# A transformer layer with FP8 attention and a routed feed-forward: its preparation split by token halves, its input rounding spread over the items, its shared expert moved

### What does this kernel compute?

```python
x = x + tanh(g_xattn) * xattn(_layernorm(x), ctx)
x = x + tanh(g_ffn) * ffn(_layernorm(x))

def xattn(h, cond):
    ln_out = _ln(h, ln_w, ln_b)
    # _fp8_linear: xq = fp8(bf16(clip(ln_out / in_scale, -448, 448))); (xq * in_scale) @ wq.T * w_scale
    q, k, v = ...                      # _fp8_linear of ln_out; q and k are normalised per head
    core = gqa(q, k, v)                # softmax over the 256 tokens of the batch
    qx = ...                           # _fp8_linear of ln_out, normalised per head
    kx, vx = split(cond @ w_kv_x.T)    # kx normalised per head
    xout = gqa(qx, kx, vx)             # softmax over the 64 context rows
    catq = fp8(bf16(clip(concat(core, xout) / proj_smooth, -448, 448)))
    return catq @ wproj.T * (proj_in_scale * proj_w_scale)

def ffn(x):
    scores = sigmoid(x @ w_router); top_vals, top_idx = top_k(scores, 2)   # shares sum to 1
    out = sum over e of combine[:, e] * ((silu(x @ w1[e]) * (x @ w3[e])) @ w2[e])
    return out + (silu(x @ ws1) * (x @ ws3)) @ ws2
```

### Which lines change?

Tokens are normalised and transposed in two halves of 512, the rows on VectorE instead of GpSimd and into the banks that the weight slabs use. Only batch 0 is scaled and rounded ahead of the first projection; each later batch is done in four pieces (two kinds, one half of the channels), at items 1 to 4, 8 to 11 and 12 to 15. The slabs come in another order; the context's keys and values use separate banks for the two halves of the context, and the key split goes to GpSimd. The first projection slab's split and the last value slab's go into item 0, and the second item's normalisation behind item 0's maxima. At the expert head the row list comes ahead of the weight map, and the first `up` of the shared expert's second half stands where the rows of the first blocks are fetched; three more weight splits stand before the blocks. At the end the sums of the two later quarters are loaded first.

```diff
-SLABS = ((K_CK, 0), (K_CK, 1), (K_CV, 1), (K_CV, 0), (K_Q, 0), (K_V, 0), (K_K, 0), (K_QX, 0),
-         (K_Q, 1), (K_QX, 1), (K_Q, 2), (K_QX, 2), (K_K, 1), (K_Q, 3), (K_QX, 3), (K_V, 1))
+SLABS = ((K_CK, 0), (K_CK, 1), (K_Q, 0), (K_K, 0), (K_QX, 0), (K_CV, 1), (K_CV, 0), (K_V, 0),
+         (K_Q, 1), (K_QX, 1), (K_K, 1), (K_Q, 2), (K_QX, 2), (K_Q, 3), (K_QX, 3), (K_V, 1))
+TOKENS = NW, NW + 1
+BANKS = (0, 1, 2, TOKENS[0], 3, 4, 8, 9, 10, 11, TOKENS[1], 12, 13, 14)
+QUANT_ITEMS = {first + 2 * c + h: (b, c, h) for b, first in ((1, 1), (2, 8), (3, 12)) for c in range(C) for h in range(2)}
...
-AHEAD = 6
+AHEAD = 8
...
+        kxn = plo[:, 2048:6144].bitcast(F32)
+        x1 = [xn[:, h, 0:4 * H].rearrange("p (n d) -> p n d", n=4) for h in range(2)]
+        xT = stage[:, :].rearrange("p (c n) -> p c n", c=C)
...
-            slab(2)
-            slab(3)
+            for n in range(2, 5):
+                slab(n)
             tokens(1)
-            sp.dma_start(wr_sb[:, :].rearrange("p (c e) -> p c e", c=C), wr.rearrange("(c p) e -> p c e", p=P)).then_inc(s["ld_tables"], 16)
-            for n in range(4, 12):
+            sp.dma_start(wr_sb[:, :].rearrange("p (c e) -> p c e", c=C), wr.rearrange("(c p) e -> p c e", p=P)).then_inc(s["ld_wr"], 16)
+            for n in range(5, 15):
                 slab(n)
...
-            for n in range(4):
+            for n in (2, 3, 0, 1):
...
-            def ln_transposes(c):
-                pe.wait_ge(s["x1_done"], NT)
-
-                pe.wait_ge(s["vx_lo" if c else "kx_aff"], 2)
-                for n in range(NT):
-                    last = nc.tensor.transpose(bank(4 + 2 * c + n // 4, P, (n % 4) * P), x1[:, n * H + c * P:n * H + (c + 1) * P], ident)
-                last.then_inc(s["lnT_ps"], 1)
+            def bank_free(v):
+
+                if v >= 0:
+                    n, c = BANKS[v // 2], v % 2
+                    if n < NW:
+                        pe.wait_ge(s["wlo_done"], unit(n, c) + 1)
+                    else:
+                        pe.wait_ge(s["ln_out"], 2 * (n - NW) + c + 1)
+
+            def ln_transposes(h):
+                pe.wait_ge(s["x1_done"], 4 * h + 4)
+                for c in range(C):
+                    v = turn(TOKENS[h], c)
+                    bank_free(v - 4)
+                    for n in range(4):
+                        last = nc.tensor.transpose(bank(v % 4, P, n * P), x1[h][:, n, c * P:(c + 1) * P], ident)
+                    last.then_inc(s["lnT_ps"], 1)
...
+            def context_keys(m):
+                context_products(m, 0)
+                context_products(m, 1).then_inc(s["kv_ps"], 1)
+
             def context_values(m):
-                if m == 0:
-                    pe.wait_ge(s["v_hi"], 4)
-                    pe.wait_ge(s["v_lo"], 4)
-                else:
-                    pe.wait_ge(s["vx_lo"], m)
+                pe.wait_ge(s["kx_aff"], m + 1)
...
             weight_product(0)
             weight_product(1)
+            weight_product(2)
+            pe.wait_ge(s["ctx_hi"], 1)
+            pe.wait_ge(s["ctx_lo"], 1)
+            pe.wait_ge(s["wlo_done"], 4)
             context_keys(0)
+            ln_transposes(0)
+            context_keys(1)
+            weight_product(3)
             weight_product(4)
+            context_transposes(0)
+            context_transposes(1)
+            pe.wait_ge(s["v_hi"], 4)
+            pe.wait_ge(s["v_lo"], 4)
             context_values(0)
-            context_transposes(0)
-            weight_product(6)
-            context_keys(1)
+            weight_product(8)
             context_values(1)
-            weight_product(7)
-            context_transposes(1)
-            ln_transposes(1)
-            ln_transposes(0)
-            weight_product(8)
             weight_product(9)
...
-            pe.wait_ge(s["y1_done"], 8)
-            for kind, n in ((0, 4), (1, 7), (2, 6)):
-                pe.wait_ge(s["quant"], 5 + kind)
+            pe.wait_ge(s["quant"], 4)
+            pe.wait_ge(s["vx_lo"], 2)
+            for kind, n in ((0, 2), (2, 3), (1, 4)):
                 pe.wait_ge(s["wlo_done"], unit(n, 1) + 1)
                 project(0, (kind,), 4, fresh=True)
-            pe.wait_ge(s["quant"], 8)
             pe.wait_ge(s["v_lo"], 6)
             project(0, (3,), 4, fresh=True)
             weight_product(10)
             weight_product(11)
+            ln_transposes(1)
             weight_product(12)
+            pe.wait_ge(s["xn_done"], 1)
+            pe.wait_ge(s["vraw_done"], 1)
+            transpose_heads(0, 0, 2, 4)
+            transpose_heads(0, 2, 2, 4, 5)
+            transpose_heads(0, 8, 1, 1, 4)
             weight_product(13)
             weight_product(14)
             pe.wait_ge(s["wlo_done"], 2 * len(turned))
+            pe.wait_ge(s["ln_out"], 4)
             project(1, (0, 2, 1, 3), fresh=True)
-            pe.wait_ge(s["xn_done"], 1)
-            transpose_heads(0, 0, 2, 4)
-            transpose_heads(0, 2, 2, 4, 3)
-            transpose_heads(0, 8, 1, 1, 4)
-            pe.wait_ge(s["ld_vx"], 16 * 4 * B)
-            pe.wait_ge(s["vraw_done"], 1)
+            pe.wait_ge(s["ld_vx"], 16 * 8)
             pe.wait_ge(s["aff_done"], 3)
             item(0, 0, first=True)
...
-            pe.wait_ge(s["f_map"], 1)
             at_reg = {}
 
             def address(b):
                 at_reg[b] = pe.value_load(weight_at[0:1, b:b + 1], min_val=EBASE, max_val=EBASE + (E - 1) * EW)
 
-            address(0)
+            up(1, 0, 1)
             down(0, 1, 1)
-            down(0, 2, 0)
...
             block_transposes(0)
+            pe.wait_ge(s["f_map"], 1)
+            address(0)
+            down(0, 2, 0)
             block_transposes(1)
             for b in range(BLOCKS + 2):
                 if b < BLOCKS:
...
                     block_down(b - 2)
                 if b + 2 < BLOCKS:
                     block_transposes(b + 2)
+            pe.wait_ge(s["g_h"], BLOCKS)
+            up(1, 1, 0)
             pe.wait_ge(s["g_y"], BLOCKS)
-            up(1, 0, 1)
-            up(1, 1, 0)
             down(1, 0, 1)
             up(1, 2, 1)
             down(1, 1, 0)
             pe.wait_ge(s["f_diag"], 8)
-            for n in range(4):
-                if n % 2 == 0:
-                    pe.wait_ge(ld_y[2 + n // 2], 32)
-                for k in range(2):
-                    mm(bank(6 + n // 2, H, (n % 2) * H), diag[:, n, k, :], y_in[2 + n // 2][:, k, n % 2, :], False, False, skip_group_check=True)
+
+            def share_products(q):
+
+                pe.wait_ge(ld_y[q], 32)
+                for n in range(2 * q - 4, 2 * q - 2):
+                    for k in range(2):
+                        last = mm(bank(4 + q, H, (n % 2) * H), diag[:, n, k, :], y_in[q][:, k, n % 2, :], False, q == 3 and k == 1, skip_group_check=True)
+                return last
+
+            share_products(2)
             down(1, 2, 1)
+            share_products(3).then_inc(s["f_down"], 1)
...
+            def ln_out(h):
+                for c in range(C):
+                    act.wait_ge(s["lnT_ps"], 2 * h + c + 1)
+                    copy(xT[:, c, h * 512:(h + 1) * 512], bank(turn(TOKENS[h], c) % 4)).then_inc(s["ln_out"], 1)
+
+            def inputs_out(b, c, h):
+
                 act.wait_ge(s["inputs_ready"], 1)
-                act.wait_ge(s["lnT_ps"], 2 - c)
-                if n >= 4:
-                    act.wait_ge(s["quant"], n - 3)
-                copy(y1[n % 4], ps[:, 4 + 2 * c:6 + 2 * c, :].rearrange("p a b -> p (a b)"), scale=in_w[:, 2 * k + c:2 * k + c + 1],
-                     bias=in_b[:, 2 * k + c:2 * k + c + 1]).then_inc(s["y1_done"], 1)
+                act.wait_ge(s["ln_out"], 2 * (b // 2) + c + 1)
+                wait(act, "quant", 4 * b + 2 * c + h - 3)
+                for k in range(2 * h, 2 * h + 2):
+                    last = copy(yb[:, c, k, :], xT[:, c, b * S:(b + 1) * S], scale=in_w[:, 2 * k + c:2 * k + c + 1], bias=in_b[:, 2 * k + c:2 * k + c + 1])
+                last.then_inc(s["y1_done"], 1)
 
             w_evacuate(0)
             w_evacuate(1)
             act.wait_ge(s["ld_ctx"], 16)
             copy(chi, cT).then_inc(s["ctx_hi"], 1)
-            straight_heads(2)
-            straight_heads(3)
+            w_evacuate(2)
+            straight_heads(5)
             context_squares(0)
+            ln_out(0)
+            context_squares(1)
+            for c in range(C):
+                for h in range(2):
+                    inputs_out(0, c, h)
+            straight_heads(6)
+            w_evacuate(3)
+            context_affine(0)
+            context_affine(1)
             w_evacuate(4)
-            straight_heads(5)
             context_value_heads(0)
-            context_affine(0)
-            key_split_heads(0)
-            w_evacuate(6)
-            context_squares(1)
+            straight_heads(7)
             context_value_heads(1)
-            w_evacuate(7)
-            scaled(0)
-            context_affine(1)
```

(221 more changed lines are left out.)

59 lines of the change are left out of this document (13 added, 46 removed).

### What did one profiled run look like?

One profiled execution on the slowest core, in us unless ns is written; L12 is line 12 of the kernel. 1 busy time (PEld: TensorE's weight loads), 2 busy tenths in 40 slices (PEclk: granted clock), 3 DMA queues, 4 the chain that ended last, 5 costly groups with the idle time before them and its releaser, 6 DMA issues.

```text
span 547.0 us, 12469 instructions
## 1 busy us (share of the span) xinstructions
PE 489.9 (90%) x4285; PEld 392.0 (72%) x4285; DVE 432.4 (79%) x967; ACT 384.9 (70%) x1066; POOL 322.1 (59%) x367
## 2 busy tenths in 40 slices
PE   5683975899999999999999999999999885789986
PEld 4362863788888888888888888888887752566755
DVE  3551956799999888888888999989999978586634
ACT  3552945898889777877788788878888764476641
POOL 0725016688777756676667667765777510787740
PEclk9786896999999999999999999999999999799999
DMA  8727351211121000000000000000111321454225
GB/s 265 215 60 194 84 187 33 78 46 41 40 66 53 1 2 1 2 2 1 3 2 1 1 3 1 2 1 2 40 40 37 120 78 40 106 170 96 87 79 181
DMA packets 16576, 33.61 MB, mean 61 GB/s; under 512 B 2973, under 2 KB 9633, under 8 KB 16514
## 3 DMA queue, kind: packets, MB, share of 16 engines
q1 hardware_dynamic: 14306, 27.69, 16.9%
q0 software_dynamic: 2208, 5.12, 3.3%
HBM read 25.46 MB, written 6.16 MB: 58 GB/s over the span
## 4 chain that ended last, share of the span: by engine, by line
PE 79%; DVE 9%; ACT 5%; POOL 3%; issue 2%; DMA 1%; DVEq 0%; SPq 0%; ACTq 0%; POOLq 0%
PE ps L381 62%; PE ps L480 6%; PE ps L531 5%; PE ps L537 2%; POOL xn L1711 2%; PE ps L734 2%; POOL rstd L1716 1%; DVE wlo L1140 1%; PE ps L715 1%; ACT q L779 1%; DVE xn L1214 1%; DMA ring<-in_wall 1%; DVE late L1449 1%; DVE var L1205 1%; DVE bn L1097 0%
## 5 line engine op out<-in xcount | busy, mean ns | idle before, releaser
L1731 POOL TENSOR_SCALAR late<-late,rinv 128x256 f32<-128x256 f32 x128 | 72.1, 575 | 73.9 <-DVE rinv L1246 73.9
L381 PE MATMUL ps<-whi,xq 128*128 128x128 f16 (+1 forms) x512 | 93.3, 249 | 5.9 <-DVE xn L1217 3.1
L381 PE MATMUL ps<-wlo,xq 128*128 128x128 bf16 (+1 forms) x512 | 89.8, 249 | 0.0
L1722 POOL TENSOR_TENSOR qklo<-q,late 128x512 bf16<-128x512 f32 x64 | 74.1, 1158 | 25.0 <-DVE late L1226 25.0
L904 ACT ACTIVATE late<-ps,negmax 128x256 f32<-128x256 f32 x128 | 59.5, 470 | 30.9 <-DVE negmax L1238 30.9
L1716 POOL TENSOR_TENSOR rstd<-var,mhalf 128x10 f32<-128x10 f32 x32 | 63.0, 1970 | 22.0 <-DVE var L1209 22.0
L779 ACT ACTIVATE q<-ps,aff 128x512 f32<-128x512 f32 (+2 forms) x98 | 71.2, 729 | 6.6 <-PE ps L436 5.2
L381 PE MATMUL ps<-late,vuse 128*128 128x256 f32 x256 | 67.8, 392 | 0.8 <-ACT late L779 0.8
L381 PE MATMUL ps<-phi,catq 128*128 128x256 f16 x256 | 57.7, 273 | 1.2 <-DVE catq L1280 1.2
L381 PEld LDWEIGHTS ps<-whi,xq 128*128 128x128 f16 x512 | 50.7, 99 | 10.4 <-issue 3.5
L381 PE MATMUL ps<-plo,catq 128*128 128x256 bf16 x256 | 57.6, 273 | 0.0
(11 more groups left out here) (211 smaller groups left out, 1339.3 us busy)
## 6 DMA issues: line engine op xcount, KB each, us to landing
ring<-in_wall SPq DMA_DIRECT2D x16, 512.0 KB, 3.8
ring<-in_ffn SPq DMA_DIRECT2D x11, 512.0 KB, 3.6
ring<-in_wp SPq DMA_DIRECT2D x8, 512.0 KB, 4.3
ring<-sums SPq DMA_DIRECT2D x8, 256.0 KB, 4.7
rows<-stage SPq DMA_DIRECT2D x2, 768.0 KB
x_sb<-in_x SPq DMA_DIRECT2D x2, 512.0 KB, 8.2
vxhi<-phi SPq DMA_DIRECT2D x8, 128.0 KB, 2.4
vxlo<-plo SPq DMA_DIRECT2D x8, 128.0 KB, 2.5
```

Source lines behind the costliest of these rows:

```text
L381: return nc.tensor.matmul(o, lhsT, rhs, start=start, stop=stop, **k)
L1722: PL.tensor_tensor(qklo[:, cols], q32[:, cols], qk[:, cols], ALU.subtract).then_inc(s["qlo_done"], 1)
L1731: last = PL.tensor_scalar(prob[:, cols], prob[:, cols], rinv[:, n:n + 1], 1.0, ALU.mult, ALU.mult)
```

### How long did it take before?

| what | value |
|---|---|
| median of 3 runs | 548.49 us (541.0 to 548.62) |
| the profiled execution's own time | 548.76 us |
| its span | 547.0 us |
| granted TensorE clock, mean | 0.963 |
| PE busy | 489.9 us (90%) |
| DVE busy | 432.4 us (79%) |
| ACT busy | 384.9 us (70%) |
| POOL busy | 322.1 us (59%) |
| chain that ended last | PE 79%; DVE 9%; ACT 5%; POOL 3%; issue 2%; DMA 1% |
| PE busy tenths in 40 slices | 5683975899999999999999999999999885789986 |

### What happened to the run time?

The kernel now needs 1.2% less time.

The changed kernel takes 540.12 us (median of 20 runs, 538.12 to 542.23) against 548.29 us (541.0 to 549.62): a ratio of 0.9881, interval 0.9859 to 0.9902 (worked out from the fast runs alone; the quotient of the two medians is 0.985). By the medians it is 8.2 us faster where 20 us were forecast. The profiled execution took 540.83 us with a span of 539.0.

The account below looks back on a forecast made before the run. The prediction saw the preparation as a serial chain with no engine saturated, and TensorE, VectorE and ScalarE nearly full from 110 us on. It summed 548.5 - 18 + 4 - 4 - 2 to about 528 us, range 517 to 538.

Parts of the forecast that it names:

- the gain up to item 2: Preparation and first items: about 18 us kept, 2 us from maxima no longer behind the second normalise, 1 us charged for moved slabs.
- The first projection earlier by about 17 us: Preparation: first projection waits for context values, their tails and three late slabs, at about 45 us; about 18 us kept.
- The chain behind it stays as it is: Behind the first projection: power, head transposes and second projection stay, so about 18 us are kept.
- the reordered maxima: First items: maxima no longer stand behind the second normalise, 2 us gained.
- The slabs moved into item 0 cost 1 us: Item 0: the weight slabs moved into it are charged 1 us.
- The pieces cost 3 us: Items: twelve pieces add about 0.8 us ScalarE and 0.6 us VectorE each, nearly filling them in items 1 to 4; 3 us charged.
- The rival that the prediction named: Items and preparation: near-full ScalarE and VectorE stall TensorE 1.5 us in twelve items, slabs come late; near 556 us, slower 0.03.
- late slabs that hold the first projection to 58 us: Preparation, part of the slower case: late slabs hold the first projection to 58 us, leaving about 10 us gained.
- The tail gives 4 us: Expert head and end: moved tile fills TensorE's gap, shortens the 10.24 us end stretch by some 3 us; 4 us with earlier row list.

### Why was the prediction wrong?

**The main cause.** The change to the preparation, the rounding and the tail takes 14.4 us from the stretch up to item 1 and 3.7 us from the tail, and gives 10.1 us back between item 1 and item 31, which leaves 8 us. Of those 10.1 us, 7.6 were one collision. VectorE's last rounding pass of a piece, 0.28 us when alone, began 0.04 to 0.07 us behind a 1.15 us subtraction of GpSimd and took 1.23 to 1.26 us, in ten of the twelve pieces (a piece is a quarter of a later batch, rounded beside an item). The normalisation for which TensorE waits stood behind it, and the period of eight items went from 11.03 to 11.77 us (12.28 in the first). With one wait added, by which GpSimd begins only when that pass is done, the pass took 0.284 us, the period was 11.03 us again and the kernel 532.43 us against 540.12. Against the forecast of 528 us two steps failed: the cost of the pieces, by some 5 us, and the gain up to item 2, by some 7. The collision is the most that a single edit gave back; without it the kernel lies 4 us above the forecast.

**The first projection earlier by about 17 us: right.** It was forecast for about 45 us and began at 45.35 us, against 61.91 before, 16.6 us sooner. The forecast kept 18, as it counted from 63.65 us, when the last operands were rounded; the matmuls of the first kinds were running by then. That the context values' tails would then bound it held as well: VectorE ended them at 45.25 us.

**The chain behind it stays as it is: wrong.** With 18 us kept and 2 more for the reordered maxima, item 1 should have come 20 us sooner; the profile shows 14.4. From the end of the first projection to the start of the second it took 18.2 us instead of 13.0. The normalised rows, transposes and copies of the later 512 tokens now stand in there, and so do the first item's query heads, which before stood behind the second projection. The second projection took 4.1 us instead of 2.8, at a granted clock of 0.67 instead of 1.00. From its end to item 1 it then took 19.4 us instead of 23.6: 4.2 us gained, where the forecast had 2. With the later tokens' work left out as well as the pieces, the stretch between the projections was 4.8 us shorter, of which up to 1.5 us is clock; yet item 1 came only 1.2 us earlier, since TensorE did the next matmuls at a granted clock of 0.66 and 0.68, the second projection in 4.49 us instead of 2.83. Four executions with the same preparation reached item 1 at 86.7, 86.9, 89.8 and 90.5 us: in the first two the second projection took 2.8 us at a clock of 1.00, in the others 4.1 us at 0.67 and 5.3 us at 0.50. Of the kernel before one execution was profiled, and its runs spread from 541.0 to 549.6 us. How much of the missing 5.6 us is order and how much clock stays open.

**The slabs moved into item 0 cost 1 us: too little.** The step from item 1 to item 2 took 12.97 us instead of 10.82, 2.15 more, and 12.96 also without the pieces. The chain there runs through ScalarE's and GpSimd's work on the moved slab; that this is the cause is read from the chain and wasn't tried by itself.

**The pieces cost 3 us: wrong, and this is the step behind the main cause.** Without them the same items took 8.2 us less. The forecast added up durations, 0.6 us of VectorE and 0.8 us of ScalarE for each piece, and set them against the room in a period. Alone, the three VectorE passes take 0.86 us and ScalarE's two 1.11, both more than forecast, and still they fit: with the added wait, items 9 to 17 with all pieces took 88.53 us, against 88.23 without, and all items together 0.7 us more. What was missed is that VectorE and GpSimd may hold each other up (the pass took 0.28 us alone and 1.24 behind GpSimd's subtraction), so the room of one depends on when the other starts.

The rival that the prediction named, a stall in each of the twelve items, was the right place with half the size, 0.74 us in eight items, 1.0 us in two and nothing in the last two, and with another reason: not the engines' load. That the place was right was luck, then. Its other half, late slabs that hold the first projection to 58 us, did not come (45.35 us).

The Trainium skill, page "SBUF — State Buffer", section "SBUF: two separate sides", says that VectorE and GpSimd share a pair of SBUF ports as an exclusive lock: whichever instruction starts first keeps the pair to its end, if VectorE's runs in a mode that uses two ports or reads two SBUF tensors. The trace agrees both ways, though it doesn't record in which mode a pass ran. Where GpSimd was first, the last pass took 1.24 us and ended 0.15 us behind GpSimd's subtraction, in ten of ten. Where VectorE was first, GpSimd was the longer one: in all twelve pieces the first rounding pass began 0.05 us ahead of a GpSimd product, which took 0.71 us, against 0.61 in 31 of 32 items when the pieces were left out:

```profile
235.38 0.29 DVE L1171 TENSOR_SCALAR yb<-yb 128x512 f16<-128x512 bf16 x1
```

```profile
235.43 0.71 POOL L1782 TENSOR_TENSOR late<-late,rinv 128x256 f32<-128x256 f32 x1 [0.48 <-DVE rinv L1275]
```

In items 3 and 5 the last pass and the subtraction began within 0.003 us of each other; there the pass took 0.28 us and the subtraction 1.30 instead of 1.15.

**The tail gives 4 us: right.** The shared half's first tile filled the gap at the expert head (TensorE busy 10.85 of 12 us; 8.37 with the old tail put back, 7.37 in the kernel before), and the end came to hang on the loads of the sums. With the old tail put back the kernel took 544.38 us, 4.3 us more. What the tile gave and what the earlier row list gave was not tried apart.

### What carries over to other kernels?

Before work is moved into a full pipeline stage, look up what the neighbour engine runs at that moment, not only how much room there is: in a periodic stage an unlucky start repeats in every period. A short instruction whose duration has two values in one trace (here 0.28 and 1.24 us for the same shape) may be held by something that the waits don't list; set it beside the other engines' timeline. The cure may be a wait: to hold GpSimd back 0.4 us in each of twelve items saved 7.7 us in all. And before a stage is compared between two profiles, look at its granted clock: the same preparation reached item 1 anywhere from 86.7 to 90.5 us.

### What did the runs show of the hardware?

Not every GpSimd instruction with two SBUF operands held VectorE up. The power of 128x10 elements, recorded at 1.96 us, lay over the whole middle rounding pass in all twelve pieces, and the pass took 0.285 to 0.289 us. By the Trainium skill's page "SBUF — State Buffer", section "SBUF: two separate sides", a VectorE pass in a mode with two ports would have waited for it. The measurement decides: this pass, with the shape and the duration of an unhindered last pass, did not wait. What sets the two cases apart wasn't tried.

The same collision stands in the preparation. Two of batch 0's four clamps took 1.25 and 1.24 us beside GpSimd's slab tails (1.31 and 1.20 us), in the 2.72 us of the chain at 27.29 us; the other two took 0.29 and 0.28. That was not changed in any run.

TensorE's granted clock in the thin preparation differs from execution to execution of the same order of work. From 30 to 45 us it was 0.77 in the profile after, and 0.86, 0.88 and 0.89 in three others. The second projection ran at the upper level (1.00, 2.4 GHz) in two of these four and took 2.8 us; it ran at the lower one (0.50, 1.2 GHz) in another and took 5.3 us, and at 0.67, a mean of the two levels, in the profile after, in 4.1 us. The windows of these, first the added wait's run, then the profile after, then the old tail's:

```profile
65.00:68.00 3.00, 2.93 (x35) 2.73 (x36) 0.09 (x2) 0.02 (x1) 0.00 (x0) 1.00 0.65 261
```

```profile
66.30:70.40 4.10, 4.07 (x33) 3.45 (x34) 0.05 (x1) 0.00 (x0) 0.00 (x0) 0.67 0.85 318
```

```profile
65.70:71.10 5.40, 5.34 (x34) 4.28 (x35) 0.09 (x2) 0.00 (x0) 0.00 (x0) 0.50 0.40 162
```

Idle time just before does not tell them apart: TensorE had idled 2.92 us ahead of one that ran at 1.00, and 2.56 us ahead of one that ran at a mean of 0.62 over its 4.49 us (that kernel leaves out the later tokens' rows and transposes).
